# Softmax sums laid out batch by batch, with the reciprocals of three batches taken inside the attention

**Profile.** How to read it: one execution, slowest core, us unless ns; L and a number is a source line. 1 busy time by engine, 2 the same in 40 slices (tenths; PEclk the granted TensorE clock), 3 DMA queues, 4 the chain that set the end, 5 groups by cost and what they waited for, 6 DMA issues and landing times. The chain is left out here.

```text
span 2723.4 us, 39661 instructions
## 1 busy us (share of the span) xinstructions
PE 2217.0 (81%) x13710; PEld 1663.6 (61%) x13714; DVE 1748.1 (64%) x3811; ACT 1193.0 (44%) x1694; POOL 539.7 (20%) x524
## 2 busy tenths in 40 slices
PE   5898728993999689999999997999726968529992
PEld 4433428993633278888888883333516966429992
DVE  4598347985789356868786775775445756626663
ACT  3476415661277524454444442665313533224440
POOL 4111233334311120000000001010243241151114
PEclk7799768996999789999999996999858988759996
DMA  4432017642522025545455543221015332053313
GB/s 141 148 105 70 21 62 236 224 157 84 166 70 73 8 58 160 173 129 177 149 156 154 166 144 80 60 60 28 5 54 189 126 87 54 26 177 101 107 48 102
DMA packets 187711, 295.20 MB, mean 108 GB/s; under 512 B 25040, under 2 KB 105449, under 8 KB 187552
## 3 DMA queue, kind: packets, MB, share of 16 engines
q1 hardware_dynamic: 179872, 274.65, 32.9%
q0 software_dynamic: 7680, 18.52, 2.3%
HBM read 238.28 MB, written 55.31 MB: 108 GB/s over the span
## 5 line engine op out<-in xcount | busy, mean ns | idle before, releaser
L830 ACT ACTIVATE att_probs<-att_ST 128x1024 f32<-128x1024 f32 x384 | 378.1, 1023 | 203.2 <-PE att_ST L691 99.4
L791 DVE TENSOR_REDUCE att_M<-att_SA 128x1 f32<-128x512 f32 x512 | 318.6, 683 | 77.2 <-PE att_SA L676 74.8
L676 PE MATMUL att_SA<-att_Ks,att_Qs 48*128 48x512 f32 x768 | 285.3, 518 | 28.8 <-DMA att_Qs<-qparts 15.4
L676 PEld LDWEIGHTS att_SA<-att_Ks,att_Qs 48*128 48x128 f32 x768 | 116.5, 195 | 199.0 <-DVE att_M L791 110.4
L81 PE MATMUL experts_Y<-matrices_W_high,experts_hT_high 128*128 128x256 f32 x768 | 227.1, 296 | 1.4 <-DVE experts_hT_low L76 1.3
L691 PE MATMUL att_ST<-att_Qs,att_Ks 50*128 50x512 f32 x768 | 188.1, 466 | 37.1 <-DMA att_Qs<-att_mT 22.4
L83 PE MATMUL experts_Y<-matrices_W_high,experts_hT_low 128*128 128x256 f32 x768 | 214.7, 280 | 0.0
L82 PE MATMUL experts_Y<-matrices_W_low,experts_hT_high 128*128 128x256 f32 x768 | 214.7, 280 | 0.0
L728 PE MATMUL att_O<-att_probs,att_Vg 128*32 128x512 f32 x1536 | 211.3, 623 | 1.6 <-ACT att_probs L830 1.6
L2027 DVE CAST experts_hT_high<-experts_h 128x320 fp32r<-128x320 f32 (+1 forms) x320 | 175.1, 554 | 50.8 <-ACT experts_h L1981 49.7
L76 POOL TENSOR_TENSOR matrices_W_low<-matrices_raw,matrices_W_high 128x2048 fp32r<-128x2048 f32 x29 | 133.8, 4615 | 365.6 <-ACT matrices_W_high L1971 365.6
(11 more groups left out here) (424 smaller groups left out, 5745.9 us busy)
## 6 DMA issues: line engine op xcount, KB each, us to landing
gated_raw<-in_w_gated SPq DMA_DIRECT2D x136, 384.0 KB, 4.3
matrices_raw<-in_L_ffn_w SPq DMA_DIRECT2D x32, 1024.0 KB, 6.3
gated_comb<-comb SPq DMA_DIRECT2D x128, 256.0 KB, 3.7
matrices_raw<-in_L_ffn_W SPq DMA_DIRECT2D x16, 1024.0 KB, 6.9
att_Ks<-kparts SPq DMA_DIRECT2D x96, 128.0 KB, 2.8
att_Qs<-qparts SPq DMA_DIRECT2D x96, 128.0 KB, 3.2
qparts<-att_probs SPq DMA_DIRECT2D x36, 256.0 KB
kparts<-att_probs SPq DMA_DIRECT2D x32, 256.0 KB
```

Of the source, the lines that this page charges most:

```text
L676: nc.tensor.matmul(SA[:, slot, :], Qs[rows, g, j2, qt * P:(qt + 1) * P], Ks[rows, g, j2, :], start=True, stop=True).then_inc(sa_ready, 1)
L791: ins = nc.vector.tensor_reduce(M[:, G % 2, c:c + 1], SA[:, at % RING, :], AX.X, ALU.max)
L830: nc.scalar.activation(probs[:, kt % 2, j2], ST[:, j2], ACT.Exp).then_inc(exp_done, 1)
```

**Starting point.**

| what | value |
|---|---|
| median of 3 runs | 2722.29 us (2718.23 to 2723.46) |
| the profiled execution | 2725.44 us, span 2723.4 us |
| busy: PE, PEld, DVE, ACT, POOL | 2217.0, 1663.6, 1748.1, 1193.0, 539.7 us |
| reciprocals of the three layers | begin at 299.9, 935.0 and 1925.4 us of the span |
| one reciprocal (128x256) | 1753 ns |

**Computes.**

```python
B, S, D, H, DK = 4, 512, 256, 16, 16
scores = jnp.einsum('bhqd,bhkd->bhqk', q, k) / jnp.sqrt(jnp.float32(DK))
p_attn = jax.nn.softmax(scores, axis=-1)
attn_out = jnp.einsum('bhqk,bhkd->bhqd', p_attn, v)
x = x + (attn_out.transpose(0, 2, 1, 3).reshape(B, S, D) @ Wo.T + bo)
```

**Patch.** The tile of sums is laid out by batch, then group, so that each group's sums are one transfer from four rows of `AO` to eight partitions, issued one group after its own (in the last batch also at once). When VectorE has done its last maxima, it takes the reciprocals of the first three batches and splits them; SyncE moves these rows (six transfers) in the last group's turn. The output phase begins with the rows of three batches; the reciprocals of the last batch are taken there, behind the first five scalings, and its rows moved after them. The low part of `Wo` is computed after the second scaling. The 0/1 matrix follows the new order of rows.

```diff
+        self.parts = ph.sb("parts", [P, 2, self.W], F32R)
+        self.rows = ph.sb("rows", [2 * H, N - S], F32R)
-    def move_sums(self, eng, k, sem, g, first, last):
-        per = self.A // B
-        for j in range(GH):
-            row, h = j * HS + DH, j * NG + g
-            eng.dma_start(self.sums[h * self.A + first * per:h * self.A + last * per, :],
-                          k.AO[row:row + 1, g, first * S:last * S]).then_inc(sem, 16)
+    def partitions(self, first, last):
+        return slice(first * P // B, last * P // B)
+
+    def move_sums(self, eng, k, sem, g, b):
+        first = (b * NG + g) * P // (B * NG)
+        eng.dma_start(self.sums[first:first + P // (B * NG), :], k.AO[DH:P:HS, g, b * S:(b + 1) * S]).then_inc(sem, 16)
+
+    def move_rows(self, eng, sem, part, b, rows):
+        eng.dma_start(rows[part * H:(part + 1) * H, :].bitcast(F32),
+                      self.parts[self.partitions(b, b + 1), part, :].bitcast(F32)).then_inc(sem, 16)
+
+    def take_reciprocals(self, nc, dve, first, last, inverted, part_ready):
+        at = self.partitions(first, last)
+        nc.vector.reciprocal(self.sums[at], self.sums[at]).then_inc(inverted, 1)
+        dve.wait_ge(inverted, 1)
+        nc.vector.tensor_copy(self.parts[at, 0, :], self.sums[at]).then_inc(part_ready, 1)
+        dve.wait_ge(part_ready, 1)
+        nc.vector.tensor_tensor(self.parts[at, 1, :], self.sums[at], self.parts[at, 0, :].bitcast(F32), ALU.subtract
+                                ).then_inc(part_ready, 1)
...
     heads_attend_phase, sync:
+                def keep_sums(G):
+                    b, g = divmod(G, NG)
+                    sp.wait_ge(o_copied, G + 1)
+                    o.move_sums(sp, k, sums_there[b], g, b)
...
                         load_stacks(sp, b + 1, g)
+                        if G:
+                            keep_sums(G - 1)
                     else:
-                        sp.wait_ge(o_copied, G + 1)
                         if g == 0:
-                            for before in range(NG):
-                                o.move_sums(sp, k, out_needs, before, 0, B - 1)
-                        o.move_sums(sp, k, out_needs, g, B - 1, B)
+                            keep_sums(G - 1)
+                        if G + 1 == NGB:
+                            for part in range(2):
+                                sp.wait_ge(part_ready, part + 1)
+                                for early in range(B - 1):
+                                    o.move_rows(sp, rows_early, part, early, o.rows[:, early * S:(early + 1) * S])
+                        keep_sums(G)
...
     heads_attend_phase, vector:
                 keep_turned(NGB - 1)
+                for b in range(B - 1):
+                    dve.wait_ge(sums_there[b], 16 * NG)
+                o.take_reciprocals(nc, dve, 0, B - 1, inverted, part_ready)
...
     heads_output_phase, sync and tensor:
-                    sp.dma_start(rows[part * H:(part + 1) * H, :].bitcast(F32), parts[:, part, :].bitcast(F32)).then_inc(rows_there, 16)
+                    o.move_rows(sp, rows_there, part, B - 1, rows[B - 1])
...
+                    if c == B - 1:
+                        pe.wait_ge(rows_there, 32)
...
-                pe.wait_ge(rows_there, 32)
                 pe.wait_ge(spread_ready, 1)
...
     heads_output_phase, vector:
-                step = Steps(dve, dve_step)
-                step.after(v.reciprocal(inv[:], o.sums[:]))
-                v.tensor_copy(parts[:, 0, :], inv[:]).then_inc(part_ready, 1)
-                dve.wait_ge(part_ready, 1)
-                v.tensor_tensor(parts[:, 1, :], inv[:], parts[:, 0, :].bitcast(F32), ALU.subtract).then_inc(part_ready, 1)
                 v.tensor_copy(spread[:], o.spread).then_inc(spread_ready, 1)
-                dve.wait_ge(w_high, 1)
-                low_part(v, Wo[:], o.raw[:]).then_inc(spread_ready, 1)
...
                 for u in range(NG + 1):
                     scale(u)
+                    if u == 1:
+                        dve.wait_ge(w_high, 1)
+                        low_part(v, Wo[:], o.raw[:]).then_inc(spread_ready, 1)
                     if u - 1 in EARLY:
                         low_early(u - 1)
+                o.take_reciprocals(nc, dve, B - 1, B, inverted, part_ready)
```

More of the change, by code:

```diff
@@ L484, in heads_attend_phase @@
         v_set, out_needs = ph.sem("v_set"), ph.sem("out_needs")
+        sums_there = [ph.sem(f"sums_there{b}") for b in range(B)]
+        inverted, part_ready, rows_early = ph.sem("inverted"), ph.sem("part_ready"), ph.sem("rows_early")
         sa_ready, sa_free, m_split = (ph.sem(n) for n in ("sa_ready", "sa_free", "m_split"))
@@ L607, in _ @@
                         load_stacks(sp, b + 1, g)
+                        if G:
+                            keep_sums(G - 1)
                     else:
-                        sp.wait_ge(o_copied, G + 1)
                         if g == 0:
-                            for before in range(NG):
-                                o.move_sums(sp, k, out_needs, before, 0, B - 1)
-                        o.move_sums(sp, k, out_needs, g, B - 1, B)
+                            keep_sums(G - 1)
[5 more added lines that the diff above has]
+                        keep_sums(G)
                 if layer == 0:
                     sp.wait_ge(k.cleared, 16 * NGB)
-                sp.wait_ge(out_needs, 16 * (len(o.loads) + 1 + 2 * H))
+                sp.wait_ge(out_needs, 16 * (len(o.loads) + 1))
+                sp.wait_ge(rows_early, 16 * 2 * (B - 1))
+                sp.wait_ge(sums_there[B - 1], 16 * NG)
             @block.tensor
@@ L943, in heads_output_phase @@
         spread = ph.sb("spread", [2 * H, NG, P], F32R)
-        inv = ph.sb("inv", [P, o.W])
-        parts = ph.sb("parts", [P, 2, o.W], F32R)
-        rows = ph.sb("rows", [2 * H, N], F32R)
+        last_rows = ph.sb("last_rows", [2 * H, S], F32R)
+        rows = [o.rows[:, c * S:(c + 1) * S] for c in range(B - 1)] + [last_rows[:]]
+        inverted = ph.sem("inverted")
         EARLY = (1, 3)
@@ L949, in heads_output_phase @@
         Y = ph.ps("Y", [P, 4, S])
-        spread_ready, r_ready, scaled, high, split, y_ready, added, dve_step, w_high = (
-            ph.sem(n) for n in ("spread_ready", "r_ready", "scaled", "high", "split", "y_ready", "added", "dve_step", "w_high"))
+        spread_ready, r_ready, scaled, high, split, y_ready, added, w_high = (
+            ph.sem(n) for n in ("spread_ready", "r_ready", "scaled", "high", "split", "y_ready", "added", "w_high"))
         split_early = ph.sem("split_early")
@@ L965, in spread_inverses @@
                     c, g = divmod(u, NG)
+                    if c == B - 1:
+                        pe.wait_ge(rows_there, 32)
                     if u >= 2:
                         pe.wait_ge(scaled, u - 1)
-                    nc.tensor.matmul(R[:, u % 2, :], spread[:, g, :], rows[:, c * S:(c + 1) * S], start=True, stop=True
+                    nc.tensor.matmul(R[:, u % 2, :], spread[:, g, :], rows[c], start=True, stop=True
                                      ).then_inc(r_ready, 1)
@@ L2927, in constants @@
     row = np.arange(2 * H) % H
-    c["c_spread"] = np.ascontiguousarray(((row[:, None, None] // NG == p[None, None, :] // HS)
-                                          & (row[:, None, None] % NG == np.arange(NG)[None, :, None])).astype(np.float32))
+    c["c_spread"] = np.ascontiguousarray(((row[:, None, None] % GH == p[None, None, :] // HS)
+                                          & (row[:, None, None] // GH == np.arange(NG)[None, :, None])).astype(np.float32))
     c["c_before"] = (p[:, None] < p[None, :]).astype(np.float32)
```

**Estimate beforehand.** Bounds taken: SyncE's transfer queue and the seam to the output phase, in three layers. 22.4 us plus 17 us (5.7 a layer) gave 39.4 us, from 2722.3 to about 2683; predicted 2682 us, between 2668 and 2696.

**Effect.** Run time went down by 1.8%.

The kernel after took 2671.56 us (median of 4 runs, 2667.63 to 2674.88) against 2721.59 us of the kernel before, measured beside it: 0.9817 of the time, 95% interval 0.9801 to 0.9833, so 50.0 us less. The forecast was 2682 us; its sum gave 39.4 us less.

A forecast was written before the change was run, and what follows sets the result against it.

The forecast's parts named there:

- The wait for the maxima: TensorE's wait for row maxima behind twenty small SyncE transfers, three layers: all 22.4 us counted as gained.
- That the new order issues the maxima about 12 us earlier: SyncE, last batch: two transfers instead of twenty before the maxima, issued in under 1.5 us; maxima about 12 us earlier.
- The seam: Last copy to output phase, each layer: 1.5 us from fewer issues, 5.4 us from reciprocal to spread product.
- The low part of Wo between two scalings: Output phase: its 1.21 us no longer hides behind the transfer, a cost set against the seam's gain.
- The last batch's reciprocals: Output phase: some 2.5 us of VectorE while TensorE already projects, counted as nothing.
- The few us allowed for a clock that falls less in the shorter gaps: Shorter gaps: a clock falling less could add a few us of gain, outside the 39.4 us sum.
- The feared end: Twelve earlier groups a layer: loads pushed back 1.3 us each, 47 us against 39.4, giving 2730 us; slower 0.02.

**Why the prediction held, and which of its steps was too small.**

The main cause of the 50.0 us (2721.59 to 2671.56) is two waits taken off the path of each of three layers. One is TensorE's wait for row maxima that stood behind twenty small transfers in SyncE's order: with only the sums moved earlier, in the old layout, the kernel took 2697.4 us instead of 2724.0, 26.5 us less. The other is the seam, where TensorE waited for the reciprocals and their transfer: with everything changed but twenty transfers put back in one place, the kernel took 2698.1 us, 25.9 us less than before, part of it from a shorter block. The new seam on top of the early sums brought 21.8 us. Point by point:

- The wait for the maxima, forecast at 22.4 us for the layers together: right in place and cause, too small in size. The forecast took the length of the waits (8.2, 7.7 and 6.5 us) for their price. The two groups of heads in and behind the wait became 9.8, 8.8 and 7.8 us shorter, 26.4 in all. Of this 23.3 us lie in the group that waited. The other 3.1 us lie in the next group, which TensorE began at 1.2 GHz in the kernel before (granted 0.50 from 275.5 to 280.0 us in layer 0, 0.56 behind the waits of layers 1 and 2) and ran at full clock in the kernel after. Against a second profiled execution of the kernel after they are 2.5 us, as its clock was low there for a while in layer 0 (0.66 from 265 to 270 us) without any such wait. The whole attention became 10.4, 6.8 and 8.9 us shorter, 26.1 in all; the smaller gain of layer 1 comes from its first group of heads, which ran at 1.2 GHz throughout and took 2.0 us longer; whether the change has a part in that is not shown.
- That the new order issues the maxima about 12 us earlier, with two transfers of sums before them: 13.2 us, counted from the copy that releases the sums, as only one of the two was still to be issued then. Its argument, that the order of issue on SyncE counts, was borne out by the run with 64 early transfers a layer, which lost the waits just the same. The Trainium skill, "DMA: Bandwidth & Descriptors", section "Anatomy of one DMA — SWDGE (gpsimd) path", says that DMA engines do not wait on semaphores and that any such wait happens on the issuing sequencer before dispatch. The trace agrees for SyncE: in layer 0 of the kernel before, the block of twenty was first issued at 258.19 us, when the copy that it waited for had ended, and the maxima, which lay ready at 258.1 us, were issued only at 272.69, behind the block and one more transfer.
- The seam, forecast at 1.5 + 5.4 = 6.9 us a layer: measured 7.3 to 7.4. From the last copy to the first work of the output phase it went from 4.6 to 2.9 us, and from there to the spread product from 6.2 to 0.5 us.
- The low part of Wo between two scalings, forecast to cost 1.2 us a layer: the stage from spread product to projection grew by 0.7, 0.9 and 0.6 us. Part of its 1.22 us went into time that VectorE had idle: in layer 0 before, it was busy for 5.01 of the stage's 6.20 us.
- The last batch's reciprocals, counted as nothing: VectorE takes them from 294.62 us on, while TensorE projects, and no projection became longer.
- The projection, no gain counted: layer 0 gave back 3.9 us in the profiled execution, because the clock was full again 3.5 us behind the first projection instead of some 12.6. When the same kernel ran again it rose late in all three layers (33.7 to 33.9 us), and its span was still 45.3 us shorter than that of the kernel before. So this part is luck of the execution; how much of such luck is in the 50.0 us between the medians is not known, as only one execution of each measurement was profiled.
- The few us allowed for a clock that falls less in the shorter gaps: true of the stretch behind the maxima (the 3.1 us above), not of the seam, where the clock was at half for most of the way from the spread product to the projection, as before (granted 0.51 and 0.50 in layer 0).
- The feared end, 1.3 us of delay in each of 36 earlier turns: with 2.44 us of issues in every turn, in the run with the sums alone, the attention of layers 1 and 2 was still 8.9 and 7.3 us shorter than before, and each of the groups from the second to the thirteenth took as long as before (11.1 and 14.1 us). There was room in those turns.

The profiled spans differ by 11 us more than the forecast's sum: 3.7 in the attention, 1.3 in the seam, 1.5 in the spread stage and 4.4 in the projection. The step that failed by size is thus the first one, "I count all 22.4 us as gained, because nothing else ran in it": the group behind the wait also ran in part at half clock, and taking the waits off brought 26.4 us (25.5 against the second execution). The range held the time.

**What to carry to other kernels.**

Where an engine waits for a transfer, look at what its issuing engine issued just before: a block of small transfers that could go at any earlier time, put in front of one that is needed now, can delay it by the block's whole issue time (here 13.77 us, of which TensorE, with other work left, waited 8.17). Spread such blocks over turns that have room; here twice as many transfers left those turns as long as they were. At a seam between phases, whatever depends only on earlier batches (here the reciprocals, their split and the moved rows) can be taken while the last batch is still in work, so that the next phase starts on ready operands and the last batch's share hides behind its first products.

**What the runs showed of the hardware.**

A transfer's issue on SyncE, about 0.6 us, cost the same whether it carried one row of 512 numbers (4 in 2.43 us in the kernel before) or four rows at once (0.56 to 0.60 us in the kernel after). The sixteen rows of 1536 numbers in the block of twenty took 0.66 us each for the most part; with pieces of two rows and of four, the block put back took 11.06 us instead of 13.77. The reciprocal took 1.75 us on 128 partitions, 1.73 on 96 and 1.75 on 32, so splitting it by batches makes it no cheaper in all.

In the kernel after, the granted clock stayed at full through the 3.4 us from the last copy to the spread product in layers 0 and 2 and averaged 0.72 in layer 1; in the stage behind, where TensorE was busy for 3.6 to 4.2 of some 7 us, it averaged 0.50 to 0.60 in all three. What made it fall was not separated. Its return in the projections of the five profiles came about 3 to 3.5 us behind the first projection in three of fifteen and 11 to 13 us behind it in the others, for the same instructions. The Trainium skill, "TensorE: Matmul & The Clock Gate", Part 1, says that the number of slow matmuls at a kernel's start varies between runs of the same kernel. The traces show the like in mid-kernel: 30.4 and 33.9 us for the projection of layer 0 in two executions of one kernel.
